# Second expert's w2 in the first's w1 space, routers in other banks and groups, and the next layer's first tiles inside linear attention

**Profile.** The page is one execution under the profiler, slowest core; times in us unless marked ns, Lnnn a source line. Parts: engine busy times, 40 slices in busy tenths (PEclk is TensorE's granted clock), DMA queues, the critical chain, the costliest instruction groups (busy, mean ns, idle before and its releaser), DMA issues.

```text
span 3410.8 us, 48253 instructions; the slowest of 8 cores (3360.4 to 3410.8 us)
## 1 busy us (share of the span) xinstructions
PE 3135.8 (92%) x16066; PEld 1285.4 (38%) x16066; DVE 1449.3 (42%) x2180; ACT 1754.3 (51%) x2001; POOL 722.0 (21%) x838
## 2 busy tenths in 40 slices
PE   4899999997999999996999899799988888998999
PEld 2332222223432222223444344355544444443444
DVE  4545555565545555542223121266655542322222
ACT  3349999993269999881222232244444442332221
POOL 4310000002310000111312320322222422223111
PEclk9999999998999999998999899899999989999999
DMA  9200010124010000226412720411111625414111
GB/s 180 52 1 1 13 38 25 43 69 133 13 26 1 25 25 32 76 56 167 99 56 81 142 69 38 105 63 63 63 57 50 124 74 122 114 50 99 50 50 50
DMA packets 78989, 221.32 MB, mean 65 GB/s; under 512 B 13152, under 2 KB 17312, under 8 KB 78368
## 3 DMA queue, kind: packets, MB, share of 16 engines
q1 hardware_dynamic: 53824, 163.13, 14.6%
q0 software_dynamic: 24928, 55.11, 10.5%
HBM read 204.06 MB, written 69.21 MB: 80 GB/s over the span
## 4 chain that ended last, share of the span: by engine, by line
PE 72%; DVE 7%; ACT 6%; issue 6%; DMA 5%; POOL 2%; SPq 2%; another core or an unknown queue 0%; DVEq 0%; ACTq 0%; POOLq 0%
PE wide L1003 13%; PE bank L910 11%; PE wide L982 10%; PE wide L900 7%; PE bank L1029 6%; PE wide L1052 6%; ACT e_sb L1551 5%; PE bank L1149 3%; PE bank L816 3%; PE bank L920 3%; PE bank L838 3%; PE bank L736 2%; PE wide L790 1%; DVE pv_x L1281 1%; SPq L600 1%
## 5 line engine op out<-in xcount | busy, mean ns | idle before, releaser
L1551 ACT ACTIVATE e_sb<-wide 128x1024 bf16<-128x1024 f32 x1024 | 1020.8, 1026 | 93.1 <-PE bank L910 42.8
L910 PE MATMUL bank<-e_sb,v_sb 128*128 128x512 bf16 x2048 | 621.7, 382 | 17.4 <-DVE pv_x L1281 14.2
L1003 PE MATMUL wide<-h_sb,w2s 128*128 128x512 bf16 x2048 | 466.7, 385 | 25.6 <-DMA w2s<-fW,idxw 20.1
L982 PE MATMUL wide<-f_xnT,w1s 128*128 128x512 bf16 x2048 | 448.3, 380 | 1.8 <-ACT f_xnT L1609 1.4
L1570 ACT ACTIVATE h_sb<-wide,b1f 128x512 bf16<-128x512 f32 x256 | 175.7, 687 | 487.9 <-PE wide L982 465.8
L900 PE MATMUL wide<-ring,k_sb 64*128 64x512 bf16 x2048 | 401.8, 388 | 21.1 <-ACT e_sb L1551 13.6
L436 POOL TENSOR_TENSOR rt<-raw,cos_t 128x512 bf16<-128x512 bf16 x128 | 147.7, 1154 | 1011.4 <-DVE raw L1319 772.9
L1003 PEld LDWEIGHTS wide<-h_sb,w2s 128*128 128x128 bf16 x2048 | 200.6, 99 | 269.2 <-issue 45.7
L982 PEld LDWEIGHTS wide<-f_xnT,w1s 128*128 128x128 bf16 x2048 | 200.8, 98 | 245.5 <-issue 5.7
L1580 ACT ACTIVATE rs_sb<-wide,b2f 128x512 bf16<-128x512 f32 x128 | 88.0, 687 | 383.0 <-PE wide L1003 383.0
L900 PEld LDWEIGHTS wide<-ring,k_sb 64*128 64x128 bf16 x2048 | 102.1, 93 | 448.0 <-issue 448.0
(11 more groups left out here) (245 smaller groups left out, 3565.2 us busy)
## 6 DMA issues: line engine op xcount, KB each, us to landing
f_xt<-xs SPq DMA_DIRECT2D x64, 512.0 KB, 4.3
a_xt<-xin SPq DMA_DIRECT2D x48, 512.0 KB, 4.1
b_xt<-xs SPq DMA_DIRECT2D x36, 512.0 KB, 4.0
xs<-f_xt SPq DMA_DIRECT2D x32, 512.0 KB, 5.3
xs<-b_xt SPq DMA_DIRECT2D x32, 512.0 KB, 2.6
yout<-f_xt SPq DMA_DIRECT2D x32, 512.0 KB, 5.0
xs<-a_xt SPq DMA_DIRECT2D x28, 512.0 KB, 2.8
a_xe<-xin SPq DMA_DIRECT2D x16, 512.0 KB, 9.3
```

The costliest lines, as they stand in the source:

```text
L910: ins = t.matmul(half[4 + hh], v_sb[:, kc, hp, hh * 64:hh * 64 + 128], e_sb[:, i % 4, hh * 512:(hh + 1) * 512], start=(kc == 0), stop=(kc ...
L982: ins = t.matmul(half[fc % 2], f.w1[s][:, c, fc * 128:(fc + 1) * 128], f.xnT[G % 2][:, c, :], start=(c == 0), stop=(c == NCH - 1))
L1003: ins = t.matmul(half[2 + jc % 2], f.w2[fc // 8][:, fc % 8, jc * 128:(jc + 1) * 128], f.h[:, fc, :], start=(fc == 0), stop=(fc == NFC - 1))
L1551: a.activation(e_sb[:, i % 4, :], wide[i % 2][:].rearrange("p a b -> p (a b)"), AF.Exp, scale=INV_SCALE_A).then_inc(sm["ex"], N("ex", (s, i)))
```

**Starting point.**

| | before |
|---|---|
| time, median of 3 runs | 3418.78 us (3418.14 to 3534.26) |
| profiled execution, its own time | 3412.46 us |
| its span, slowest core (core 0) | 3410.8 us |
| spans of the eight cores | 3360.4 to 3410.8 us |
| TensorE matmul busy | 3135.8 us (92%) |
| ScalarE busy | 1754.3 us (51%) |
| VectorE busy | 1449.3 us (42%) |
| GpSimd busy | 722.0 us (21%) |
| mean granted TensorE clock, core 0 | 0.972 |

**Task.**

```python
# feed-forward: the expert is chosen by the last row of each sequence
last = hidden_states[:, -1, :]
logits = gelu(last @ Wp1 + bp1) @ Wp2 + bp2
sel = argmax(softmax(logits), -1)
h = gelu(einsum('bsh,bhf->bsf', hidden_states, W1[sel]) + b1[sel])   # f = 2048
reasoned = einsum('bsf,bfh->bsh', h, W2[sel]) + b2[sel]
ffn = hidden_states + 0.3 * (reasoned @ Wo + bo)

# linear attention: buckets of 64 rows, 16 heads of 64
q = softmax(q * scale, -1); k = elu(k * scale) + 1
context = cumsum(k_bucket^T v_bucket) / (cumsum(k_bucket.sum) + EPS)  # shifted by one bucket
attn = q_bucket @ context

x = x + attn_a(layernorm(x))
x = x + ffn(layernorm(x))
x = x + attn_b(layernorm(x))
x = x + ffn(layernorm(x))
```

**Patch.** In a feed-forward layer the second expert's w2 is written where the first expert's w1 was, and its gather is issued in G 3: the first half after the group's last hidden product, the second half after the group's additions on GpSimd. The second sequence's router moves from G 0 to G 1. In linear attention the router's steps move from bank 6, ahead of the k projection, to bank 5, after the context products; TensorE waits for VectorE's answer only before the next transposes. Layer 3's first four tiles are loaded, normalized and transposed in steps 9, 11, 13 and 15, into a buffer of their own, in place of after the last step, where six of the sixteen hidden products of layer 3 now stand. The gathers of the first expert of layer 3 are issued two for each step from step 23, where they were issued eight at a time at steps 24, 26 and 28. The wait for all stores of layer 1 at the start of linear attention is split over the places that write over the stored buffers, and the bias row is loaded earlier. SBUF places are moved to make room.

```diff
-        f.w2 = [put(w2[i], f"w2s{n}{i}", [128, 8, D], BF16) for i in range(2)]
+        f.w2 = [[put(o[i], f"w2s{n}{s}{i}", [128, 8, D], BF16) for i in range(2)]
+                for s, o in enumerate((w2, (w1[0], w1[0] + 16)))]
...
     F_ = {1: layer(1, (0, 64), (136, 48), 32, 96, (152, 112), 120, 128, 132, 160, 192),
-          3: layer(3, (120, 64), (32, 40 + 8), 96, 16, (0, 112), 8, 152, 156, 160, 192)}
+          3: layer(3, (0, 64), (32, 48), 96, 128, (120, 112), 144, 152, 156, 160, 192)}
...
     R_ = {(1, 0): router_place("a", 180, 184), (1, 1): router_place("f1", 200, 196),
-          (3, 0): router_place("b", 36, 32), (3, 1): router_place("f3", 200, 196)}
...
-    x_q = put(0, "b_wq", [128, NCH, D], BF16)
-    x_k = put(16, "b_wk", [128, NCH, D], BF16)
+          (3, 0): router_place("b", 132, 128), (3, 1): router_place("f3", 200, 196)}
...
+    x_q = put(48, "b_wq", [128, NCH, D], BF16)
+    x_k = put(136, "b_wk", [128, NCH, D], BF16)
...
+    b_xe = put(40, "b_xe", [128, D])
+    b_xne = put(44, "b_xne", [128, D], BF16)
...
+    def extra(j):
+        return (j - 9) // 2 if j in (9, 11, 13, 15) else None
...
+    def place(key):
+        return 8 + key[1] if key[0] == 3 and key[1] < 4 else key[-1] % 8
...
-        pool_router_ones(g, n, 1)
         for G in range(2 * NG):
+            if G == 1:
+                pool_router_ones(g, n, 1)
...
-            if G == 0:
-                pool_router(g, n, 1)
-            if G == NG:
-                g.wait_ge(sm["rm"], V("rm", (n, NG - 1, NCH - 1)))
-                g.wait_ge(sm["gb2"], V("gb2", (n, 0)))
-                gather_w2(g, n, 1, range(NFC))
+                    pool_rstd(g, (2, j))
+            if G == NG - 1:
+                g.wait_ge(sm["hm"], V("hm", (n, NG - 1, NFC - 1)))
+                gather_w2(g, n, 1, range(0, 8))
...
                     g.wait_ge(sm["bos"], V("bos", n))
                 g.wait_ge(sm["prep"], V("prep", (n, k)))
                 g.tensor_add(f.xt[:, k % 8, :], f.xt[:, k % 8, :], f.bo[:]).then_inc(sm["padd"], N("padd", (n, k)))
-            if G == 0:
+            if G == 1:
+                pool_router(g, n, 1)
                 g.wait_ge(sm["rdv"], V("rdv", (n, 1, "idx")))
                 g.wait_ge(sm["gb1"], V("gb1", (n, 0)))
                 gather_w1(g, n, 1, range(NCH))
+            if G == NG - 1:
+                g.wait_ge(sm["gb2"], V("gb2", (n, 0)))
+                gather_w2(g, n, 1, range(8, NFC))
             if G == NG and n == 1:
+                g.wait_ge(sm["rm"], V("rm", (n, NG - 1, NCH - 1)))
                 load_w(g, 2, "wq", x_q, dr["bWqT"])
                 load_w(g, 2, "wk", x_k, dr["bWkT"])
...
             if j == NT + 4:
...
-            if j + 2 < nj + 4:
-                pool_rstd(g, (n, j + 2), j + 2)
+            if j + 2 < nj:
+                pool_rstd(g, (n, j + 2))
+            if extra(j + 1) is not None:
+                pool_rstd(g, (3, extra(j + 1)))
             if j == NT + 1:
                 pool_router_ones(g, 3, 0)
-            if j == NT + 8:
+            i = j - NT - 7
+            if i == 0:
                 g.wait_ge(sm["rdv"], V("rdv", (3, 0, "idx")))
-                gather_w1(g, 3, 0, range(0, NCH))
-            if j == NT + 10:
-                gather_w2(g, 3, 0, range(0, 8))
-            if j == NT + 12:
+            if 0 <= i < 4:
+                gather_w1(g, 3, 0, range(2 * i, 2 * i + 2))
+            elif 4 <= i < 8:
+                gather_w2(g, 3, 0, range(2 * i - 8, 2 * i - 6))
+            elif i == 8:
+                g.wait_ge(sm["bq_"], V("bq_", (n, nj - 1, 1)))
                 gather_w2(g, 3, 0, range(8, NFC))
...
-            sy.wait_ge(sm["lna"], V("lna", (2, NSEQ * NT + 3)))
+            sy.wait_ge(sm["lna"], V("lna", (2, NSEQ * NT - 1)))
...
+                sy.wait_ge(sm["rdv"], V("rdv", (n, 1, "idx")))
+                sy.dma_start(bbo_bc[:], dr["bbo"][0:1, :].partition_broadcast(128)).then_inc(sm["bo"], N("bo", 2, 16))
...
-        all_stored(sy)
-        sy.dma_start(bbo_bc[:], dr["bbo"][0:1, :].partition_broadcast(128)).then_inc(sm["bo"], N("bo", n, 16))
...
-            if k + 6 < nk + 4:
+            if k + 6 < nk:
                 stored(sy, (n, k))
                 load_b(sy, n, k + 6)
+            e = extra(k + 3)
+            if e is not None:
+                if e > 0:
+                    sy.wait_ge(sm["lna"], V("lna", (3, e - 1)))
+                stored(sy, (n, e))
+                load_x(sy, 3, (3, "pre", e), "ldp", b_xe[:], 0, e)
...
-                t.wait_ge(sm["tra"], V("tra", (2, NSEQ * NT + 3)))
+                t.wait_ge(sm["tra"], V("tra", (3, 3)))
+                t.wait_ge(sm["vcp"], V("vcp", (2, NSEQ * NT - 1, 1)))
...
-                if G == 0 and jc % 2 == 0:
+                if G == 1 and jc % 2 == 0:
+                    if jc == 0:
+                        t.wait_ge(sm["res"], V("res", (n, 3, 0)))
                     pe_router(t, n, 1, jc // 2, 4)
...
-                elif u == 0:
-                    t.wait_ge(sm["rdv"], V("rdv", (n, 1, "idx")))
+                if G == 1 and u == 0:
...
-                if j - NT in (3, 4, 5, 6):
-                    i = j - NT - 3
-                    pe_router(t, 3, 0, i, 6)
-                    if i == 2:
-                        t.wait_ge(sm["rac"], V("rac", (3, 0)))
-                    else:
-                        t.wait_ge(sm["rdv"], V("rdv", (3, 0, ("sq", "var", "", "lg")[i])))
                 proj(j, x_k, "wk", 6, "bk_")
             else:
-                b_flip(t, n, nj + 1)
+                pe_hidden(t, 3, 0, 0)
+                pe_hidden(t, 3, 0, 1)
             if p >= 0:
                 attend(p, 0)
                 context(p, 0)
+            e, step = extra(j), j - NT - 3
+            if e is not None:
+                t.wait_ge(sm["lna"], V("lna", (3, e)))
+                pe_flip(t, b_xne[:], 5, "tr", (3, e))
+            if 0 <= step < 4:
+                pe_router(t, 3, 0, step, 5)
             if j < nj:
                 t.wait_ge(sm["qsm"], V("qsm", (n, j, "sub")))
                 proj(j, x_v, "wv", 0, "bv_")
             else:
-                b_flip(t, n, nj + 2)
+                pe_hidden(t, 3, 0, 2)
+                pe_hidden(t, 3, 0, 3)
             if p >= 0:
                 attend(p, 1)
                 context(p, 1)
-            if j <= nj:
-                b_flip(t, n, j + 1 if j < nj else nj + 3)
+            if e is not None:
+                t.wait_ge(sm["tra"], V("tra", (3, e)))
+            if step == 2:
+                t.wait_ge(sm["rac"], V("rac", (3, 0)))
+            elif 0 <= step < 4:
+                t.wait_ge(sm["rdv"], V("rdv", (3, 0, ("sum", "sum2", "", "lg")[step])))
+            if j + 1 < nj:
+                b_flip(t, n, j + 1)
             if j == nj:
-                for fc in range(2):
-                    pe_hidden(t, 3, 0, fc)
+                pe_hidden(t, 3, 0, 4)
+                pe_hidden(t, 3, 0, 5)
             if p >= 0:
                 if j < nj:
                     t.wait_ge(sm["kst"], V("kst", (n, j, "out")))
...
-        pe_ffn(t, 3, 2)
+        pe_ffn(t, 3, 6)
...
-            if G == 0:
-                for part in range(2):
-                    dve_router(v, n, 1, part, 4)
-                flip_out(4)
-                flip_out(5)
-                dve_router(v, n, 1, 2, 4)
-                flip_out(6)
-                dve_router(v, n, 1, 3, 4)
-                flip_out(7)
-            elif G + 1 < 2 * NG:
+            if G + 1 < 2 * NG:
                 for tl in range(4):
+                    if G == 1:
+                        dve_router(v, n, 1, tl, 4)
                     flip_out((G + 1) * 4 + tl)
...
-        v.wait_ge(sm["bo"], V("bo", n))
+        stored(v, (1, nj - 8))
+        stored(v, (1, nj - 6))
...
-                if j - NT in (3, 4, 5, 6):
-                    dve_router(v, 3, 0, j - NT - 3, 6)
                 for hf in range(2):
                     v.wait_ge(sm["bk_"], V("bk_", (n, j, hf)))
                     v.tensor_scalar_min(kmin[:, hf * 512:(hf + 1) * 512], kps[hf], 0.0
                                         ).then_inc(sm["kst"], N("kst", (n, j, "min")))
+                if j - NT in (3, 4, 5, 6):
+                    dve_router(v, 3, 0, j - NT - 3, 5)
...
+                if j == 0:
+                    for k in range(nj - 4, nj):
+                        stored(v, (1, k))
...
-            for i in (j + 2,) if j < nj else (nj + 2, nj + 3) if j == nj else ():
-                dve_stats(v, (n, i), i, b_xt[:, b_slot(i), :], f"ld{b_slot(i)}", (n, i))
+            i = j + 2
+            if i < nj:
+                dve_stats(v, (n, i), b_xt[:, b_slot(i), :], f"ld{b_slot(i)}", (n, i))
+            e = extra(j + 1)
+            if e is not None:
+                dve_stats(v, (3, e), b_xe[:], "ldp", (3, "pre", e))
...
-            for fc in range(NFC):
-                a.wait_ge(sm["hm"], V("hm", (n, G, fc)))
```

(147 more changed lines are left out.)

34 lines of the change are left out of this document (13 added, 21 removed).

**Predicted.** TensorE, busy for 92% of the span, was taken to bound the kernel, with only waits removed. The terms 45 + 20 + 8 + 11 + 8 - 8 = 84 us gave 3335 us, range 3305 to 3375 us.

**Outcome.** New time over old: 0.9704, so faster.

| | before | changed |
|---|---|---|
| time, median | 3418.46 us | 3320.2 us |
| ratio, 95% interval | | 0.9704 (0.9654 to 0.9754) |
| profiled execution, its own time | 3412.46 us | 3304.26 us |
| slowest core, its span | core 0, 3410.8 us | core 7, 3302.7 us |
| TensorE matmul busy on that core | 3135.8 us (92%) | 3111.7 us (94%) |

The kernel is 3.0% faster; by the interval that is 84 to 118 us of 3418 us. In some executions one die runs at a lower clock throughout; the ratios, and the times given in the experiments, leave those out.

A forecast was written before the change was run, and what follows sets the result against it.

The forecast's parts named there:

- Feed-forward layers: Both feed-forward layers: TensorE's waits for the second router's ones (33.3 us) and second expert's w2 (20.1 us) go; 45 us net.
- Router in linear attention: Linear attention's four router steps take 99.2 us, 29 too many; hiding VectorE's answer behind the v projection returns 20 us.
- Extra tiles: Four more tiles inside linear attention, in steps TensorE nearly fills, cost about 2 us each, 8 us in all.
- Start of linear attention: Between layer 1's last store and step 1's row maximum: step 0's products done during the store bring back 8 us.
- the way into layer 3: Between the last row maximum and layer 3's first hidden product, 26 us: the next tiles' transposes, now gone, held about 11.
- Spread gathers: Last eight steps of linear attention, 157.0 us in place of 140: spreading the gathers may return 8 us.
- The forecast way to the other side: Gathers and extra tiles delay a dozen steps some 5 us each, G 3 gathers delay GpSimd's additions 20 us; near 3435 us.

**Why the prediction was right.**

The forecast was 3335 us, 84 us less, in a range of 3305 to 3375 us; 3320.2 us were measured, 3.0% less (ratio 0.9704, interval 0.9654 to 0.9754). The cause is the one that was forecast: TensorE no longer waits for the second sequence's router and for the second expert's w2 in the two feed-forward layers, nor for VectorE's answers to the router in linear attention. On quiet cores, those of the die whose ScalarE and VectorE do not stall, these came to 66 and 24 us of 100 us by which the regular marks moved. On the die with the stalls, which sets the kernel's time, spreading the gathers of linear attention gave 14 to 16 us more. The forecast total, 84 us, was too small, almost all of it in the feed-forward layers; the range covered it. The parts of the sum, one by one:

- **Feed-forward layers: right in kind, too small.** 50 us of 53 us of waits were counted, less 5 us for loads that would end last next in layer 3: 45 us. Measured were 65.8 us: 21.7 us up to G 1 of layer 1, 12.2 and 12.8 us from G 1 to G 5, and 19.1 us in G 0 of layer 3. The last figure is what came back on a quiet core with the router put back into G 0 (98.8 us in place of 79.7 from the last step of linear attention to G 1). The 53 us were core 0's; on the quiet core the waits were 49.1 us (28.5 for the router's ones, which GpSimd writes, and 20.6 for w2). The loads never became the limit in layer 3: TensorE runs through G 0 there without a wait.
- **What the rows of waits left out.** The sum took them at their face, and missed two things. Behind the waits for w2 the products ran slower: in G 4 of layer 1 the 128 products of the second matrix took 32.9 us in place of the 28.3 us of G 3, and in layer 3 33.2 us in place of 28.3. In a stretch inside that wait, where TensorE was busy for 4.2 of 10 us, the granted clock was 0.50, its 1.2 GHz level; in G 3, where it was busy throughout, it was 1.00, the 2.4 GHz level. The Trainium skill (page TensorE: Matmul & The Clock Gate, section Part 1: The HAM clock gate) says that the clock is 1.2 GHz after idling and 2.4 GHz once the engine is busy again; this trace agrees. And the wait for the ones in layer 3 was 7.3 us only because the next tiles' transposes stood ahead of it: with these gone and the router put back it was 14.3 us. So the 19.1 us are shared with the shorter way into layer 3 and cannot be told from it by rows alone. Against this, the router's own steps now lengthen the way from G 1 to G 5 by 2.6 us in each layer (286.0 us in place of four times 70.85).
- **Router in linear attention: right.** 20 us forecast, 24.5 us measured over steps 18 to 23 on the two cores compared; with its steps put back alone, 18 to 22 us returned, by the core it is compared with.
- **Extra tiles: right, a little less than feared.** 8 us forecast, 3.8 us measured over steps 1 to 18. They were not taken out alone.
- **Start of linear attention, and the way into layer 3: right.** 8 and 11 us forecast; 5.8 us, and 8.2 us (27.3 less the 19.1 of the router), measured. Neither was put back alone.
- **Spread gathers: nothing on quiet cores, twice the forecast on the die with the stalls.** 8 us were forecast because the last eight steps took 157.0 us on core 0 in place of 140. On a quiet core they took 140.5 us before and 140.7 us after: there was nothing to win. On the die with the stalls they took 154.5 to 157.0 us before (cores 0, 1 and 3) and 140.7 us after (core 7, row maxima at 2557.05 and 2697.76 us). Before, ScalarE of core 0 idled there three times with no releaser, 34.8 us in all, each time while eight gathers were issued in a row; with two gathers in each step these idle times are gone. Since the slowest core sets the time, these 14 to 16 us count. The prediction saw the loss, took half of it back and named no cause; this part was not put back alone.
- **Why w2 and the router were late: the order in a queue.** The prediction let the wait for w2 end because the data would be there earlier, and the change makes a new place for that. The place was not the reason for the wait: with the kernel before, and only the gather moved ahead of the statistics in GpSimd's program, G 4 took 70.85 us on a quiet core, no more than in the changed kernel. The gather had stood behind statistics that waited for a load and three stores. The kernel's time stayed the same in that run (ratio 0.999, interval 0.9938 to 1.0043): its slowest core, on the other die, waited 21.7 us at the output projection instead, for a VectorE that stood with no releaser. The router's ones were late in a like way: they waited for the router's last load, which stood in SyncE's queue behind an issue of 16.7 us in layer 1 and 19.2 us in layer 3. Whether an earlier place in that queue would have done in place of moving the router was not tried.
- **The forecast way to the other side exists, in a smaller size.** It had the spread gathers and the extra tiles hold up a dozen steps by 5 us, and the gathers in G 3 delay the additions on GpSimd by 20 us in both layers. The steps lost 4 us in all on a quiet core, and no wait of TensorE for the additions is left there. What the gathers delay, on one die, is ScalarE and VectorE: the changed kernel's later die ends 31 to 43 us behind the quiet one. With at most two gathers of w2 in flight, and nothing else changed, the kernel took 3273.9 us, 4.2% less than the kernel before (ratio 0.9581, interval 0.9504 to 0.9657), and both dies ended within 5 us of each other.

What stays open: why a burst of gathers stops ScalarE and VectorE, and why on one die only. The Trainium skill (page Runtime: NRT & Kernel Launch, section Instruction fetch mechanics) says that each engine fetches its program through a DMA queue of its own; a late fetch could stop an engine so, but no run here shows one. Where it can be looked for, it is not: in the changed kernel run once more, on core 7, both engines stood until 1822.4 us, and from 1805 us to then no packet of an instruction queue moved.

**What to carry to other kernels.**

Price a wait of TensorE by the stretch from one regular mark to the next, not by its row alone: behind the waits for w2 the slower products added nearly half again (4.6 and 4.9 us to 10.1 and 10.5 us). A wait can also be short only because other work stands ahead of it, and grows when that work goes (7.3 to 14.3 us here). Before giving a transfer a place of its own, follow the chain back from its issue: an in-order queue that puts it behind unrelated waits can be the whole cause. And look at several cores before trusting one, and at both dies before calling a part worthless: what gains nothing on a quiet core can gain 16 us on the core that sets the time.

**What the runs showed of the hardware.**

Where GpSimd issues eight indirect gathers in a row, about 1.2 us apart, ScalarE and VectorE of the cores of one die go on late, with no releaser in the trace: some 7 us late in the one case timed, in G 3 of layer 1 (inputs there by 1815.3 us, both engines on at 1822.4 us). ScalarE's idle times of this kind reach 15.5 us, but hold ordinary waiting too. The cores of the other die, with the same program, show almost none (one of 13 to 14 us on cores 0 and 1 when the changed kernel ran once more). On one chip it was die 0, on another die 1, for the kernel before and the variants alike. With at most two w2 gathers in flight the stalls at these gathers were gone and the later die ended 42 us earlier (3308.6 to 3266.5 us, same chip).
